# Two attentions and routed experts in one program: the passages between stages overlapped, work moved from GpSimd to VectorE, and a subtraction in two halves

### What is the reference?

```python
def reference(x, ctx):
    # first attention: 8 heads of 64; queries from layer_norm(x), keys and values from both
    xn, ln = layer_norm(ctx), layer_norm(layernorm(x))
    q = ln @ Wq / 8
    k = concat(rope(xn @ Wk), ln @ Wk);  v = concat(xn @ Wv, ln @ Wv)
    x = x + softmax(q @ k.T) @ v @ Wo
    # the block: 16 heads of 8, then the top one of 8 experts (128 -> 512 -> 128)
    h0 = layernorm(x)
    hn = layer_norm(h0)                    # with gain and offset; q2, k2, v2 are projected from it
    x2 = h0 + softmax(q2 @ k2.T / sqrt(8)) @ v2 @ wo + bo
    h2 = layer_norm(x2);  e = argmax(h2 @ gate_w + gate_b)
    return x + x2 + relu(h2 @ w1[e] + b1[e]) @ w2[e] + b2[e]
```

### Which lines change?

The rows tensor is loaded later, with the four rows that the first layer norm needs loaded on their own; the combined weights are made after the first half iteration. The layer norm application moves from POOL to DVE. The first five slots of the second pipeline (numbers -6 to -2, its preparations) are issued between the last slots of the first. Two warming matmuls in each of its first six slots are gone. In the experts, the result addition moves from POOL to DVE, the row index is kept as an integer so that no copy converts it, and seven row buffers replace six, each reloaded once its output has landed. In the second attention the maxima are subtracted in two halves of 512 columns, and each of the two exps waits for its half. The scores of the next tile wait for both halves. The diff, cut to its core:

```diff
-        NR = 6
+        NR = 7
         hr = [over((qbd[1] + kk[1])[i], 0, ROW) for i in range(NR)]
-        ids = [sb(f"ids{i}", [P, 1], U32) for i in range(2)]
...
-        def pipeline(eng, slot, first=1):
+        def pipeline(eng, slot, early, weights=None, first=1):
 
 
             for i in range(-1, first):
                 for j in range(UN):
                     slot(i, j)
+                if i == -1 and weights is not None:
+                    weights()
             with eng.Fori(first, ITER - 2) as i:
                 for j in range(UN):
                     slot(i, j)
             for i in range(ITER - 2, ITER + 1):
                 for j in range(UN):
                     slot(i, j)
+                    n = UN * (i - ITER) + j + GB
+                    if 0 <= n < len(EARLY):
+                        early(EARLY[n])
...
-        bS, bPT, bU, bO, bQ, bK, bX = bk[0:2], bk[2], bk[3], bk[4], bk[5], bk[6], bk[7]
+        bS, bPT, bU, bX, bQ, bK, bO = bk[0:2], bk[2], bk[3], bk[4], bk[5], bk[6], bk[7]
+        EARLY = range(-6, -1)
...
-            for s in range(-6, TILES + 5):
+            for s in range(EARLY[-1] + 1, TILES + 5):
...
             load_kv(0, 0)
+            for dst, h, r in ((lng, 0, R_GX), (lnb, 0, R_BX), (lng, 1, R_GL), (lnb, 1, R_BL)):
+                sp.dma_start(dst[64 * h:64 * h + 64, :],
+                             rows[r * D:(r + 1) * D].partition_broadcast(64)).then_inc(ln_rows, 16)
+            sp.dma_start(pw[:], proj_w).then_inc(weights_in, 16)
             load_kv(1, 1)
-            sp.dma_start(rowb[:], rows.partition_broadcast(P)).then_inc(rows_in, 16)
-            sp.dma_start(pw[:], proj_w).then_inc(weights_in, 16)
-            sp.dma_start(xo[:], xo_w).then_inc(weights_in, 16)
+            sp.dma_start(xo[:], xo_w).then_inc(xo_in, 16)
             load_kv(2, 0)
             load_kv(3, 1)
             sp.dma_start(x1[:], x_tiles).then_inc(x_in, 16)
+            sp.dma_start(rowb[:], rows.partition_broadcast(P)).then_inc(rows_in, 16)
             sp.dma_start(colv[:], cols).then_inc(ffn_in, 16)
             sp.dma_start(fw[:], ffn_w).then_inc(ffn_in, 16)
             load_kv(4, 0)
...
-                wait(sp, m_y, n - NR + 1)
-                wait(sp, m_ids, n - NR + 1)
+                if n >= NR:
+                    sp.wait_ge(out_sent[(n - NR) % 2], 16 * ((n - NR) // 2 + 1))
...
-            pool.wait_ge(rows_in, 16)
-            for n, (dst, h, r) in enumerate(((lng, 0, R_GX), (lnb, 0, R_BX), (lng, 1, R_GL), (lnb, 1, R_BL))):
-                wait(pool, ln_rows, n)
-                half = slice(64 * h, 64 * h + 64)
-                pool.tensor_copy(dst[half, :], rowb[half, r * D:(r + 1) * D]).then_inc(ln_rows, 1)
             pool.wait_ge(consts_in, 16)
             pool.wait_ge(ones_set, 1)
-            pool.wait_ge(ln_rows, 4)
+            pool.wait_ge(ln_rows, 64)
...
-            def ln_apply(g, par):
-                pool.wait_ge(sc_ready, g + 1)
-                wait(pool, kvT_psum, g - 1)
-                wait(pool, kvu_ready, g - 1)
-                apart(pool)
-                for b in range(GB):
-                    last = pool.tensor_scalar(group(kvn[par], b), group(kvraw[par], b), mv[par][:, 2 * b:2 * b + 1],
-                                              sc[par][:, b:b + 1], ALU.subtract, ALU.mult)
-                last.then_inc(z_ready, 1)
...
-                if jj == 0 and valid(g + 2, GROUPS):
-                    ln_apply(g + 2, j // GB)
...
+            def early(s):
+                if s == EARLY[0]:
+                    pool.wait_ge(rows_in, 16)
+                    pool.wait_ge(z_ready, GROUPS)
+                    pool.wait_ge(x1_done, 2)
+                slot2(s, s // 2)
+
+            pipeline(pool, slot, early)
...
-            def result_rows(n, q, r):
-
-                pool.wait_ge(hr_in[r], 16 * (n // NR + 1))
-                wait(pool, out_sent[q], 16 * (n // 2))
-                pool.tensor_copy(ids[q][:], hr[r][:, 2 * D:ROW]).then_inc(m_ids, 1)
-                pool.wait_ge(m_yb, n + 1)
-                pool.tensor_tensor(ys[q], yb[q], hr[r][:, D:2 * D], ALU.add).then_inc(m_y, 1)
-
             for n in range(BLOCKS):
-                result_rows(n, n % 2, n % NR)
                 pool.wait_ge(m_y, n + 1)
-                pool.wait_ge(m_ids, n + 1)
                 pool.indirect_dma_start(
-                    out, bass.IndirectOffsetOnAxis(ids[n % 2][:, 0:1], 0), ys[n % 2], None,
+                    out, bass.IndirectOffsetOnAxis(hr[n % NR].bitcast(U32)[:, 2 * D:ROW], 0), ys[n % 2], None,
                     bounds_check=N - 1, oob_is_err=False,
...
+            def weights():
+                act.wait_ge(wvT_ready, 1)
+                act.activation(wvT[:], bS[0][:], ACT.Copy).then_inc(wvT_copied, 1)
+                for h in range(2):
+                    act.wait_ge(wvo_ready, h + 1)
+                    act.activation(wvo[:, h * 512:(h + 1) * 512], bk[1 + h][:], ACT.Copy).then_inc(wvo_copied, 1)
...
             def f_exps(s, q):
-                act.wait_ge(f_sub, s + 1)
                 for h in range(2):
+                    act.wait_ge(f_sub, 2 * s + h + 1)
                     half = df[q][:, h * F:(h + 1) * F]
                     act.activation(half, half, ACT.Exp, scale=float(FD) ** -0.5).then_inc(f_exp, 1)
...
+            def early(s):
+                if s == EARLY[0]:
+                    act.wait_ge(ffn_in, 32)
+                    act.wait_ge(qkl_psum, 4 * GROUPS)
+                    act.wait_ge(kxr_psum, 2 * GROUPS)
+                slot2(s, s // 2)
+
+            pipeline(act, slot, early, weights)
...
+            def ln_apply(g, par):
+                dve.wait_ge(sc_ready, g + 1)
+                wait(dve, kvT_psum, g - 1)
+                wait(dve, kvu_ready, g - 1)
+                for b in range(GB):
+                    last = dve.tensor_scalar(group(kvn[par], b), group(kvraw[par], b), mv[par][:, 2 * b:2 * b + 1],
+                                             sc[par][:, b:b + 1], ALU.subtract, ALU.mult)
+                last.then_inc(z_ready, 1)
...
+                if jj == 1 and valid(g + 2, GROUPS):
+                    ln_apply(g + 2, par)
...
             def f_row_max(s, q):
                 dve.wait_ge(f_s_psum, s + 1)
                 sv = bank01.rearrange("p (a k) -> p a k", a=FH)
-                wait(dve, f_sub, s - 1)
+                wait(dve, f_exp, 2 * (s - 1))
                 dve.tensor_reduce(nmax[q][:], sv, AX.X, ALU.max, negate=True).then_inc(f_max, 1)
                 dve.wait_ge(f_max, s + 1)
                 wait(dve, f_pT_psum, 2 * (s - 1))
-                dve.tensor_tensor(df[q].rearrange("p (a k) -> p a k", a=FH), sv,
-                                  nmax[q].rearrange("p (a k) -> p a k", k=1).to_broadcast([P, FH, S]),
-                                  ALU.add).then_inc(f_sub, 1)
+                for h in range(2):
+                    a = slice(h * (FH // 2), (h + 1) * (FH // 2))
+                    dve.tensor_tensor(df[q].rearrange("p (a k) -> p a k", a=FH)[:, a], sv[:, a],
+                                      nmax[q].rearrange("p (a k) -> p a k", k=1)[:, a]
+                                      .to_broadcast([P, FH // 2, S]), ALU.add).then_inc(f_sub, 1)
...
+            def early(s):
+                if s == EARLY[0]:
+                    dve.wait_ge(ffn_in, 32)
+                    dve.wait_ge(x1_done, 6)
+                    dve.wait_ge(z_ready, GROUPS)
+                    dve.wait_ge(qkl_psum, 4 * GROUPS)
+                    dve.wait_ge(kxr_psum, 2 * GROUPS)
+                slot2(s, s // 2)
+
+            pipeline(dve, slot, early)
+            dve.wait_ge(x1_done, TILES)
+            dve.wait_ge(rows_in, 16)
...
+            def result_rows(n, q, r):
+                dve.wait_ge(m_yb, n + 1)
+                wait(dve, out_sent[q], 16 * (n // 2))
+                dve.tensor_tensor(ys[q], yb[q], hr[r][:, D:2 * D], ALU.add).then_inc(m_y, 1)
...
+                if valid(n - 1, BLOCKS):
+                    result_rows(n - 1, 1 - q, (n - 1) % NR)
...
-            pe.wait_ge(weights_in, 32)
-            for p in range(PAIRS):
-                last = pe.transpose(bS[0][:, p * P:(p + 1) * P], wv[:, p * P:(p + 1) * P], ident)
-            last.then_inc(wvT_ready, 1)
-            pe.wait_ge(wvT_copied, 1)
-
-            for h in range(2):
+
+            def weights():
+                pe.wait_ge(xo_in, 16)
                 for p in range(PAIRS):
-                    last = pe.matmul(bk[1 + h][:, p * D:(p + 1) * D], wvT[64 * h:64 * h + 64, p * P:(p + 1) * P],
-                                     xo[64 * h:64 * h + 64, p * D:(p + 1) * D], start=True, stop=True)
-                last.then_inc(wvo_ready, 1)
-            pe.wait_ge(wvo_copied, 2)
+                    last = pe.transpose(bS[0][:, p * P:(p + 1) * P], wv[:, p * P:(p + 1) * P], ident)
+                last.then_inc(wvT_ready, 1)
+                pe.wait_ge(wvT_copied, 1)
+                for h in range(2):
```

(60 more changed lines are left out.)

### What does the profiler show before the change?

One profiled execution on the slowest core, in us unless ns is written; L12 is line 12 of the kernel. 1 busy time (PEld: TensorE's weight loads), 2 busy tenths in 40 slices (PEclk: granted clock), 3 DMA queues, 4 the chain that ended last, 5 costly groups with the idle time before them and its releaser, 6 DMA issues.

```text
span 671.1 us, 17581 instructions
## 1 busy us (share of the span) xinstructions
PE 580.0 (86%) x5605; PEld 456.1 (68%) x5605; DVE 407.7 (61%) x1084; ACT 382.0 (57%) x1113; POOL 442.4 (66%) x600
## 2 busy tenths in 40 slices
PE   2689999999999999999789999899899959988890
PEld 2467777777777777778545676676666745888780
DVE  1465667656655666556225888788888653555450
ACT  1256676666666776667515766567676522555450
POOL 5667666777676667773255667679896573666663
PEclk9989999999999999999998999799999678999996
DMA  4402456655444558990000000000001012222220
GB/s 173 172 17 78 200 158 165 165 165 154 125 123 116 140 165 237 276 251 1 1 0 2 2 2 2 1 26 18 28 24 34 26 70 90 81 84 77 75 68 8
DMA packets 46340, 60.44 MB, mean 90 GB/s; under 512 B 2612, under 2 KB 41783, under 8 KB 45760
## 3 DMA queue, kind: packets, MB, share of 16 engines
q1 hardware_dynamic: 43488, 53.26, 27.5%
q0 software_dynamic: 2784, 6.32, 2.7%
HBM read 18.26 MB, written 41.77 MB: 89 GB/s over the span
## 4 chain that ended last, share of the span: by engine, by line
PE 49%; DVE 14%; POOL 14%; issue 11%; DMA 7%; ACT 1%; POOLq 0%; DVEq 0%; SPq 0%; ACTq 0%
PE bank L1164 9%; DMA out<-qbd_all,ids 6%; DVE rs L865 6%; POOL kvn L498 6%; PE bank L1223 6%; PE bank L1214 5%; PE bank L1204 4%; PE bank L1316 4%; PE bank L1302 4%; PE bank L1292 4%; PE bank L1346 3%; PE bank L1195 3%; POOL out L646 2%; POOL pr L524 2%; POOL qbd_all L640 1%
## 5 line engine op out<-in xcount | busy, mean ns | idle before, releaser
L524 POOL TENSOR_TENSOR pr<-pr,rsum 128x512 f32<-128x512 f32 x64 | 66.7, 1043 | 63.4 <-DVE rsum L873 63.4
L1164 PE MATMUL bank<-kvT,pw 128*128 128x256 f32 x384 | 102.9, 394 | 2.1 <-ACT qbd_all L675 1.4
L667 ACT ACTIVATE pr<-bank,nmax 128x128 f32<-128x128 f32 x256 | 91.5, 390 | 3.1 <-DVE nmax L850 3.1
L865 DVE TENSOR_TENSOR rs<-bank,cst 32x512 f32<-32x512 f32 x128 | 87.9, 687 | 2.3
L850 DVE TENSOR_REDUCE nmax<-bank 128x4 f32<-128x512 f32 x64 | 41.2, 686 | 75.8 <-PE bank L1195 75.8
L686 ACT ACTIVATE prT<-bank 128x512 f32<-128x512 f32 x64 | 38.2, 597 | 75.4 <-PE bank L1204 75.4
L1164 PEld LDWEIGHTS bank<-kvT,pw 128*128 128x128 f32 x384 | 70.9, 198 | 11.5 <-ACT qbd_all L675 2.5
L1214 PE MATMUL bank<-prT,kvu 128*128 128x256 f32 x256 | 71.8, 403 | 3.5 <-ACT prT L686 3.5
L1223 PEld LDWEIGHTS bank<-wvo,uT 128*128 128x128 f32 x512 | 59.6, 191 | 11.9 <-ACT uT L695 11.9
L1223 PE MATMUL bank<-wvo,uT 128*128 128x128 f32 x512 | 65.7, 281 | 2.2 <-ACT uT L695 2.2
L498 POOL TENSOR_SCALAR kvn<-kvraw,mv,sc 128x128 f32<-128x128 f32 x64 | 50.1, 797 | 24.5 <-DVE kvu L845 24.2
(11 more groups left out here) (141 smaller groups left out, 1318.5 us busy)
## 6 DMA issues: line engine op xcount, KB each, us to landing
sorted_rows<-fillb SPq DMA_DIRECT2D x14, 2441.5 KB, 11.8
kvraw<-kv_rows SPq DMA_DIRECT2D x16, 256.0 KB, 2.9
qbd_all<-sorted_rows SPq DMA_DIRECT2D x27, 128.5 KB, 2.1
x<-x_tiles SPq DMA_DIRECT2D x1, 2048.0 KB, 8.0
w1s<-moe_w SPq DMA_DIRECT2D x1, 2048.0 KB, 7.7
w2s<-moe_w SPq DMA_DIRECT2D x1, 2048.0 KB, 13.2
kk_all<-sorted_rows SPq DMA_DIRECT2D x12, 128.5 KB, 2.1
rowb<-rows SPq DMA_DIRECT2D x1, 1024.0 KB, 7.1
```

Source lines behind the costliest of these rows:

```text
L524: pool.tensor_tensor(pv, pv, rsum[q][:, 0:PAIRS].rearrange("p (a k) -> p a k", k=1) .to_broadcast([P, PAIRS, P]), ALU.mult).then_inc(p_nor ...
L667: last = act.activation(pr[q][:, p * P:(p + 1) * P], bS[q][:, p * P:(p + 1) * P], ACT.Exp, bias=nmax[q][:, p:p + 1], accum_out=esum[q][:, ...
L865: last = dve.tensor_tensor(blocks(rs)[to], blocks(bK)[frm], cst[frm, C_SIN:C_SIN + S].rearrange("p (b k) -> p b k", b=1).to_broadcast([32, ...
L1164: last = pe.matmul(out[:, a * GB * S:(a + 1) * GB * S], w[:, p * P:(p + 1) * P], kv.rearrange("p (b k) -> p b k", b=GB)[:, :, first:first ...
```

### What were the times without the change?

| what | value |
|---|---|
| time, median of 3 runs | 671.55 us (670.42 to 676.94) |
| profiled execution: time, span | 672.88 us, 671.1 us |
| busy in the span: PE, DVE, ACT, POOL | 580.0, 407.7, 382.0, 442.4 us |
| one group of the first attention (from its chain of waits) | 19.12 us |
| first scores of the first attention | 33.58 us |
| POOL's layer norm application kvn, 128x128, x64 | 797 ns each |
| exps of the second attention, 128x512, x64 | 622 ns each |
| windows 45 to 100 us: PE, DVE, POOL busy | 51.86, 35.53, 38.26 us |
| windows 600 to 640 us: PE, DVE, POOL busy | 34.93, 20.70, 26.27 us |

### What happened to the run time?

The kernel now needs 6.8% less time.

| kernel | median us | lowest to highest | runs |
|---|---|---|---|
| before | 671.59 | 670.42 to 676.94 | 4 |
| after | 626.35 | 624.8 to 631.53 | 4 |

The ratio is 0.9325, 95% interval 0.9251 to 0.94: 45.2 us less by the medians, against 38.5 forecast, and inside the stated range. The profiled execution took 631.53 us, the longest of the four, with a span of 629.7 us at a granted clock of 0.943 (before: 671.1 us at 0.964).

The account below looks back on a forecast made before the run. The first attention was taken to bound the kernel's first half, with TensorE busiest but its transposes waiting for POOL. Terms: 671.5 - 22 - 9 - 4 - 3 + 1 = 633.5 us as written; forecast 633, range 622 to 646.

Parts of the forecast that it names:

- First attention: Kernel's first half: POOL's four layer norm subtractions delay TensorE's transposes; on VectorE, about 1.5 us saved per group, -22 us.
- The experts: Expert stage: copied index and addition leave POOL, but the issue, landing and two-buffer loop stays and VectorE blocks, -3 us.
- The passage: Last residual to second attention's first scores: preparations run beside the last slots, 13 us less what they hold up, -9 us.
- The start: Before the first scores: POOL no longer waits 5.70 us for the rows tensor, but combined weights must be made, -4 us.
- The halves: Second attention: earlier first exp shortens nothing; two instructions add at most 0.1 us in 32 tiles, +1 us.
- The rival, VectorE as the pacing engine: Everywhere: VectorE's added work sets the pace and dropped warming matmuls cost clock, near 690 us; chance of slower 0.02.

### Why the prediction came out as it did

The prediction was 633 us with a range of 622 to 646, for a measured 626.35 (ratio 0.9325). The direction, the range and the largest term held; one step was wrong, on the experts, and several sizes were off. What made the kernel faster is, in the main, that POOL's work no longer stands in PE's way: the first attention took 18.4 us less and the experts 15.5 us less of the 41.4 us between the two profiled executions (by the medians, 45.2 us), and the passage between the attentions gave 13.1.

**First attention: the main cause, forecast 22 us, measured 18 to 21 (a cost of POOL's on PE's path).** The step said that POOL's four subtractions stand ahead of the scaling of the probabilities, that PE's transposes wait 23.4 us for it, and that on VectorE they would cost nothing. The wait fell to 1.5 us, a group of four slots from 19.12 to 17.43 us, and the stage from 306.5 to 288.1 us. Giving only the subtractions back to POOL brought the wait to 24.3 us, the group to 19.1 us, the stage to 309.3 us, and the time to 646.2 us, 19.8 us over the changed kernel. In the stretch from 160 to 280 us PE was busy 120 of 120 us after the change (110.5 before), so it bounds the stage now. The subtractions took 705 ns each on the mean on VectorE instead of the 330 assumed: two of each four took 0.33 us, the two beside POOL's instructions 0.96 and 1.31. That did no harm: in the group looked at, the next maximum began at 147.25 us, 0.07 us after its scores, just as the four ended.

**The experts: forecast 3 us, measured 10.8 to 15.5. This is the step that failed.** It said that the copy of the indices and the addition leave POOL, "but the loop through issue, landing and two buffers stays". The loop was not the limit. POOL's own instructions were: an issue of 1.00 us, copy and addition of 0.60, and a gap of 0.79 before the next issue make 2.40 us, in a stage whose blocks took 2.46. With copy and addition on POOL again, and the seven row buffers kept, a block took 2.51 us, the stage 17.5 us more, and the kernel 637.1 us, 10.8 over the changed one. The kernel before with four output buffers in place of two kept its issues 2.41 us apart and gained 2 us in the stage, so that is what the loop was worth. After the change a block takes 2.05 us, and PE is busy 69.5 of 70 us in the middle of the stage. What misled was the chain of waits, which puts landed outputs down as releasers of POOL's issues. The gap before those issues was 0.79 us also where the profile named the addition.

**The passage: forecast 9 us, measured 3.5 to 5.2 in the time and 10.6 in its own stretches.** The step took 13 us of idle passage less what the shared slots lose. In the traces that is what happened: 13.1 us less from the last residual to the first maximum, and 1.1 to 2.5 us lost in the last slots (the stage took 285.6 us with the passage put apart, and 286.7 and 288.1 us in two profiles of the changed kernel). With the passage put apart again, and the warming matmuls back, the kernel took 631.6 us, 5.2 us over the changed kernel, or 3.5 us if the two ratios to the kernel before are compared; their intervals overlap. Executions at like granted clock differ by more: 630.8 to 632.6 us at 0.967 to 0.972 with the passage apart, 618.9 to 620.0 us at 0.966 to 0.968 with it shared (the changed kernel, and it with the whole subtraction), though on another chip, on which the kernel before was 2.4 us faster too. The profiled executions of the changed kernel were at 0.943 and 0.951. So some of the gain was given back as a lower clock in several executions: the second attention took 182.2 and 182.7 us in the changed kernel's profiles, at a clock of 0.92, and 176.5 us at 0.96 with the passage apart. Whether the shared passage or the dropped warming matmuls make the low clock likelier is open. Five profiles with both changes show this stretch at 175.0, 178.0, 182.2, 182.7 and 182.7 us. Over whole executions the median clock was 0.954 in 20 with both changes (0.940 to 0.968), 0.964 in 14 of the kernel before (0.952 to 0.973), and 0.946 to 0.972 in four with the passage apart. No run took away one of the two alone.

**The start: forecast 4 us, measured 2.1, with half clock in it.** POOL no longer waits for the rows tensor. But the combined weights, matmuls and their copies, now stand between the last projection and the first scores, and PE waited for their copy last. ACT's table load of 1.28 us, which before ran while everything waited for loads, now stood ahead of its first copy. The first scores moved from 33.58 to 31.52 us. In both profiles of the changed kernel the weights' matmuls ran at half clock (0.50 in the window from 26 to 31.5 us) and took 3.09 us; in the profiles with the whole subtraction, with the passage apart and with copy and addition on POOL they took 1.71 us, and the first scores came at 30.40, 29.99 and 30.58 us. So the forecast of 4 us was near for an execution at full clock there (3.0 to 3.6). No run undid the earlier loads by themselves.

**The halves: forecast 1 us lost, measured nothing.** The step said that PE reaches the transposes after the exps anyway, since the next scores need the whole subtraction and stand ahead of them. With one subtraction the exps ended 0.57 us before the transposes, with two 1.09 us before. Two tiles took 10.87 us in both, and the kernels 620.0 (one subtraction) and 621.8 us (two) side by side, within the spread of either. The term is 0 instead of +1.

**The rival, VectorE as the pacing engine and a time near 690 us, did not come.** In the stretch from 160 to 280 us VectorE was busy 100.2 of 120 us (77.7 before) where PE was busy all of it, and 47.6 of 70 us in the middle of the experts.

Counted by stretches of the profiled executions, first attention and passage together were forecast at -31 us and came to -31.5. Start: -4 against -2.1. Experts: -3 against -15.5. The second attention with its halves: +1 against +4.0, and the sorting after it: nothing against +3.7, both at a lower granted clock (0.91 against 0.95, 0.67 against 0.74). The forecast had no term for that. The prediction also had a slip: its terms add up to -37, so 634.5 us, not the 633.5 it wrote. The total came out 6.7 us below the forecast because the experts' miss of 12.5 us outweighed the others; that it stayed in the range is in part luck, as the misses had opposite signs.

### What carries over to other kernels?

Before a loop through a DMA is taken as the limit, add up what the issuing engine does itself in one period, its gaps with it. If the sum fills the period, more buffers do not help and taking work off that engine does. The name of the releaser in the profile does not decide this; here a gap of the same 0.79 us behind two different releasers, which stayed when one of them was gone, was POOL's own. An instruction split so that its reader can start earlier pays only if the reader's reader is waiting: look at what stands ahead of that one in its own stream.

### What did the hardware show?

- The same subtraction of 128x128 float32 on VectorE, SBUF to SBUF, took 0.28 us while POOL was idle (four in 1.11 us at the start of the changed kernel) and 0.68 us on the mean while POOL worked (four in 2.70 us in the steady state: 0.96, 1.31, 0.33 and 0.33). The timeline of the changed kernel:

```profile
7.79 1.11 DVE L837 TENSOR_SCALAR kvn<-kvraw,mv,sc 128x128 f32<-128x128 f32 x4 [1.82 <-POOL sc L493]
...
144.42 1.04 POOL L517 TENSOR_TENSOR pr<-pr,rsum 128x512 f32<-128x512 f32 x1 [1.63 <-DVE rsum L872]
144.58 2.70 DVE L837 TENSOR_SCALAR kvn<-kvraw,mv,sc 128x128 f32<-128x128 f32 x4
145.42 1.27 POOL L511 TENSOR_TENSOR kk_all<-rc,rs 128x512 f32<-128x512 f32 x1
```

  The Trainium skill, page "SBUF — State Buffer", section "Who interferes with whom", says that a tensor_scalar on VectorE can enter a mode that takes the port pair shared with GpSimd, and that the later of the two then waits for the whole instruction of the other. The trace agrees: the first subtraction runs to 145.54 us beside POOL's instruction that ends at 145.46, the second from 145.46 to 146.77 beside the one from 145.42 to 146.69, and the two after it take 0.33 us each. POOL's two kept the lengths that they had in the kernel before (1.04 and 1.27 us). No run here took POOL's work away from beside the steady state's subtractions.
- POOL needed 0.79 us between the addition and the issue of an indirect DMA that waits for it, in 38 of 39 blocks (1.10 us in the other), and 1.00 us for the issue. With the addition on VectorE the issue took 0.98 us, and the shortest gap ahead of one was 0.45 us.
- PE was granted half its clock for 10 us on end in the second attention while it was busy without a pause (10.00 of 10.00 us), in some executions and not in others: in the changed kernel from 490 to 500 us, in its second profile and with copy and addition on POOL from 440 to 450 us, and not from 440 to 450 us with the whole subtraction.
